# Expert tiles in three parts, with results stored in tile order and gathered per token

### Which function is being tuned?

```python
h = _layernorm(x) * (1 + ca) + sa
x = x + ga * attention(h)                      # 16 heads of 8, ALiBi, causal softmax
h = _layernorm(x) * (1 + cb) + sb
probs = softmax(h @ router_w.T)
top_w, top_idx = top_k(probs, 2)
top_w = softmax(top_w)
y_e = silu(h @ w1[e].T) @ w2[e].T * expert_scale[e]     # 128 -> 512 -> 128
x = x + gb * sum over the 2 chosen experts of top_w * y_e
```

### What was edited?

The tokens are sorted in three parts of 512, 1,024 and 512 tokens, with 15, 23 and 15 tiles, 53 in all. A tile's results are stored by a plain DMA in the tile's own order. When a part's tiles are stored, GpSimd gathers each token's two result rows by indirect DMAs, and the weight of the choice is applied at the join on VectorE, where before it was applied in the tile. Ahead of each scatter, and of each gather but those of the last part, GpSimd writes a 128x512 block of zeros and waits for it. The rows carry 128 values in place of 130, and each token's row is kept once in place of twice. The projection, norm and routing of the last 512 tokens move from ahead of the first tile into the tile loop. VectorE's work for routing stands behind its part of the last attention group, no longer at fixed steps within it.

```diff
+PARTS = [(0, TPC), (TPC, 3 * TPC), (3 * TPC, NT)]
+NPART = len(PARTS)
+PART_OF = [k for k, (n0, n1) in enumerate(PARTS) for n in range(n0, n1)]
+NTILES = [TOPK * (n1 - n0) + E - 1 for n0, n1 in PARTS]
+MOST = max(NTILES)
+BASE = [sum(NTILES[:k]) for k in range(NPART + 1)]
+TILES = BASE[NPART]
+TILE_PART = [k for k in range(NPART) for _ in range(NTILES[k])]
 DEEP = 4
-FAR = 14
-
-
-LATE_ROUTE = {1: 0, 3: 1, 4: 2, 5: 3, 6: 4, 8: 5}
-LATE_EXP = {2: 0, 7: 1}
-LATE_COUNT, LATE_PLACE = 7, 9
-JOIN_AT = {NTILE + 8: 0, NTILE + 10: 1}
+PAUSE = 512
+ROWS_DEEP, OUT_DEEP = 6, 8
+STORE_BEHIND = 6
+
+
+LATE_PROJECT, LATE_RESIDUAL, LATE_TOKENS, LATE_TURN, LATE_LOGITS, LATE_KEEP = 3, 4, 6, 7, 9, 10
+LATE_ROUTE = {10: 0, 12: 1, 13: 2, 14: 3, 15: 4, 21: 5}
+LATE_EXP = {11: 0, 16: 1}
+LATE_COUNT, LATE_PLACE = 16, {17: 0, 18: 1, 19: 2}
+JOIN_AT = {27: 0, 28: 1, 29: 2, 30: 3, 44: 4, 46: 5, 48: 6, 50: 7, 52: 8}
+STORE_AT = {36: 0}
+SEND_BREAK = 8
...
-            def load_results(c):
-                for k, n in tile_outs(NTILE * (c // 2 + 1)):
-                    sp.wait_ge(y_out[k], n)
-                src = y_dram[c * CW * TOPK:(c + 1) * CW * TOPK, :].rearrange("(n p k) c -> p n k c", p=P, k=TOPK)
-                if c >= 2:
-                    sp.wait_ge(joined, c - 1)
-                sp.dma_start(yfin[:, c % 2, :, :, :], src).then_inc(y_in[c % 2], 16)
-
-            def store_output(c):
-                sp.wait_ge(joined, c + 1)
-                sp.dma_start(o_v[:, c * TPC:(c + 1) * TPC, :], x_sb[:, c * TPC:(c + 1) * TPC, :]).then_inc(stored, 16)
+            def store_tile(j):
+
+                sp.wait_ge(yt_s, j + 1)
+                sp.dma_start(y_dram[j * P:(j + 1) * P, :], yt[:, j % OUT_DEEP, :]).then_inc(y_out[j % OUT_DEEP], 16)
+
+            def store_output(n0, n1):
+                sp.wait_ge(joined, n1)
+                sp.dma_start(o_v[:, n0:n1, :], x_sb[:, n0:n1, :]).then_inc(stored, 16)
 
             for j in range(TILES):
                 load_tile(j)
-                if j in JOIN_AT:
-                    load_results(JOIN_AT[j])
-            for c in range(2):
-                store_output(c)
-            for c in range(2, NC_):
-                load_results(c)
-            for c in range(2, NC_):
-                store_output(c)
-            sp.wait_ge(stored, 16 * NC_)
+                if j >= STORE_BEHIND:
+                    store_tile(j - STORE_BEHIND)
+                if j in STORE_AT:
+                    store_output(TPC * STORE_AT[j], TPC * (STORE_AT[j] + 1))
+            for j in range(TILES - STORE_BEHIND, TILES):
+                store_tile(j)
+            outputs = [(TPC, 2 * TPC), (2 * TPC, 3 * TPC), (3 * TPC, NT - 2), (NT - 2, NT)]
+            for n0, n1 in outputs:
+                store_output(n0, n1)
+            sp.wait_ge(stored, 16 * (len(STORE_AT) + len(outputs)))
...
-            pe.wait_ge(place_s, 1)
-            for i in range(TPC):
-                project(NC_ - 1, i)
-            turn_late(NC_ - 1)
+            pe.wait_ge(place_s, 2)
             turn_tile(0)
             for j in range(TILES):
                 if j + 1 < TILES:
@@ -835,10 +835,15 @@
                 up(j)
                 if j:
                     down(j - 1)
-                if j == 0:
+                if j == LATE_PROJECT:
+                    for i in range(TPC):
+                        project(NC_ - 1, i)
+                if j == LATE_TURN:
+                    turn_late(NC_ - 1)
+                if j == LATE_LOGITS:
                     logits(NC_ - 1)
                 if j == LATE_COUNT:
-                    count(1)
+                    count(NPART - 1)
...
                 dve.wait_ge(down_ps, j + 1)
-                if j >= FAR:
-                    dve.wait_ge(y_out[k], 16 * (j // FAR))
-                V.scalar_tensor_tensor(yt[:, k, :], b1[:, 2 + j % 2, 0:C], xt[:, k, C + 1:C + 2], gate[:, 1, :], ALU.mult, ALU.mult).then_inc(yt_s, 1)
-
-            def join(c):
-
-                dve.wait_ge(y_in[c % 2], 16 * (c // 2 + 1))
-                xc = x_sb[:, TPC * c:TPC * (c + 1), :]
-                step(V.tensor_tensor(xc, xc, yfin[:, c % 2, :, 0, :], ALU.add))
-                V.tensor_tensor(xc, xc, yfin[:, c % 2, :, 1, :], ALU.add).then_inc(joined, 1)
-
+                if j >= OUT_DEEP:
+                    dve.wait_ge(y_out[k], 16 * (j // OUT_DEEP))
+                V.tensor_tensor(yt[:, k, :], b1[:, 2 + j % 2, 0:C], gate[:, 1, :], ALU.mult).then_inc(yt_s, 1)
+
+            def join(n):
+
+                dve.wait_ge(y_in[n], 16 * TOPK)
+                step(V.scalar_tensor_tensor(x_sb[:, n, :], yfin[:, n, 0, :], weight[:, 0, n:n + 1], x_sb[:, n, :], ALU.mult, ALU.add))
+                V.scalar_tensor_tensor(x_sb[:, n, :], yfin[:, n, 1, :], weight[:, 1, n:n + 1], x_sb[:, n, :], ALU.mult, ALU.add).then_inc(joined, 1)
+
+            residual(0)
+            residual(1)
+            scale_tokens(0)
+            scale_tokens(1)
+            scale_sums(2)
+            add_sums(2)
+            keep_logits(0)
+            route(0, 0)
+            keep_logits(1)
+            for k in range(1, 5):
+                route(0, k)
+            residual(2)
+            place_part(0)
+            scale_tokens(2)
+            route(0, 5)
             for j in range(DEEP - 1):
                 stage(j)
-            norm(NC_ - 1)
-            residual(NC_ - 1)
-            scale_tokens(NC_ - 1)
+            keep_logits(2)
+            for k in range(5):
+                route(1, k)
+            place_part(1)
+            route(1, 5)
+            scale_sums(NC_ - 1)
+            add_sums(NC_ - 1)
...
+            def space_out():
+
+                own.inc(nc.gpsimd.memset(pause[:, :], 0.0))
+                own.wait()
+
+            def send(k, n):
+
+                for b in range(TOPK):
+                    space_out()
+                    nc.gpsimd.indirect_dma_start(slot_dram, bass.IndirectOffsetOnAxis(ap=spots[:, b, n:n + 1], axis=0), slots[:, n, :], None).then_inc(sent_in[k], 16)
+
+            def send_part(k):
+
+                n0, n1 = PARTS[k]
+                pool.wait_ge(xn_s, NC_ + n1 // TPC)
+                pool.wait_ge(blank_out, BLANKS)
                 pool.wait_ge(place_s, k + 1)
-                own.wait()
-                for n in range(HALFN * k, HALFN * (k + 1)):
+                for n in range(n0, n1):
+                    if k == 1 and n == n0 + SEND_BREAK // TOPK:
+                        deviation(NC_ - 1)
+                    send(k, n)
+
+            def gather_part(k):
+
+                for m, n_out in tile_outs(BASE[k + 1]):
+                    pool.wait_ge(y_out[m], n_out)
+                for n in range(*PARTS[k]):
                     for b in range(TOPK):
-                        nc.gpsimd.indirect_dma_start(slot_dram, bass.IndirectOffsetOnAxis(ap=spots[:, b, n:n + 1], axis=0), slots[:, n, b, :], None).then_inc(sent_in, 16)
+                        if k < NPART - 1:
+                            space_out()
+                        nc.gpsimd.indirect_dma_start(yfin[:, n, b, :], None, y_dram[0:BASE[k + 1] * P, :], bass.IndirectOffsetOnAxis(ap=spots[:, b, n:n + 1], axis=0)).then_inc(y_in[n], 16)
...
-            def return_tile(j):
-
-                k = j % FAR
-                pool.wait_ge(yt_s, j + 1)
-                nc.gpsimd.indirect_dma_start(y_dram, bass.IndirectOffsetOnAxis(ap=xt_u[:, k, C:C + 1], axis=0), yt[:, k, :], None).then_inc(y_out[k], 16)
-
-            deviation(NC_ - 1)
-            double(NC_ - 1)
-            for j in range(TILES):
-                if j == LATE_PLACE:
-                    send(1)
-                return_tile(j)
+            deviation(0)
+            deviation(1)
+            deviation(2)
+            send_part(0)
+            send_part(1)
+            gather_part(0)
+            send_part(2)
+            gather_part(1)
+            gather_part(2)
```

More of the change, by code:

```diff
@@ L149 @@
 SCALE_AT = [13, 14, 20, 21]
-TABLES_AT, EMPTY_AT, BLANK_AT = 5, [6, 7, 8, 9], [11, 20, 25]
+TABLES_AT, EMPTY_AT, BLANK_AT = 5, [6, 7, 8, 9], 11
+BLANKS = 16 * -(-(TOPK * NT + 3 * (E - 1)) // NT)
 BIAS_AT = [28, 30, 32, 34]
[L152 to L169, removed]
-DEEP = 4
-FAR = 14
-LATE_ROUTE = {1: 0, 3: 1, 4: 2, 5: 3, 6: 4, 8: 5}
-LATE_EXP = {2: 0, 7: 1}
-LATE_COUNT, LATE_PLACE = 7, 9
-JOIN_AT = {NTILE + 8: 0, NTILE + 10: 1}
+SCALED_AT, ADDED_AT = {5: 0, 12: 1}, {14: 0, 15: 1}
+PROJECT = {17: 0, 18: 1, 24: 2}
+TURN = {20: 0, 21: 1, 29: 2}
+LOGITS = {22: [0], 23: [1], 30: [2]}
+ROUTE_EXP = {23: (0, 0), 26: (0, 1), 31: (1, 0), 34: (1, 1)}
+COUNT = {25: 0, 34: 1}
+PARTS = [(0, TPC), (TPC, 3 * TPC), (3 * TPC, NT)]
[6 more added lines that the diff above has]
+TILE_PART = [k for k in range(NPART) for _ in range(NTILES[k])]
+DEEP = 4
+PAUSE = 512
[8 more added lines that the diff above has]
+SEND_BREAK = 8
 def take(e, s, n):
@@ L308, in build @@
         steps128 = sb("steps128", [P, E, E])
-        count_to = sb("count_to", [P, NTILE])
+        count_to = sb("count_to", [P, MOST])
```

(149 more changed lines are left out.)

81 lines of the change are left out of this document (21 added, 60 removed).

### What does the profiler show before the change?

How to read it: one execution, slowest core, us unless ns; L and a number is a source line. 1 busy time by engine, 2 the same in 40 slices (tenths; PEclk the granted TensorE clock), 3 DMA queues, 4 the chain that set the end, 5 groups by cost and what they waited for, 6 DMA issues and landing times.

```text
span 636.4 us, 14860 instructions
## 1 busy us (share of the span) xinstructions
PE 506.6 (80%) x5756; PEld 266.6 (42%) x5756; DVE 442.6 (70%) x677; ACT 396.3 (62%) x760; POOL 154.8 (24%) x250
## 2 busy tenths in 40 slices
PE   4657788899998999979999997979644886279991
PEld 2422232333433432423432432434212886279891
DVE  3789989899989989869989899586303264024532
ACT  4822456688887888768888887765622562035450
POOL 3410000001041114103031103051540135734451
PEclk9955899999999999979999999996857689569997
DMA  5691600000154013241000001000120244246863
GB/s 143 210 283 23 102 2 1 3 4 5 34 87 155 3 62 133 51 66 20 2 4 2 3 9 19 3 1 1 51 80 21 72 145 143 75 123 202 255 203 115
DMA packets 36627, 46.33 MB, mean 73 GB/s; under 512 B 6328, under 2 KB 27512, under 8 KB 36184
## 3 DMA queue, kind: packets, MB, share of 16 engines
q1 hardware_dynamic: 33728, 39.84, 23.5%
q0 software_dynamic: 2496, 5.15, 2.3%
q10 hardware_dynamic: 336, 0.42, 0.2%
HBM read 29.45 MB, written 15.74 MB: 71 GB/s over the span
## 4 chain that ended last, share of the span: by engine, by line
PE 44%; DVE 7%; issue 6%; ACT 6%; DMA 4%; another core or an unknown queue 2%; SPq 1%; POOL 1%; DVEq 0%; POOLq 0%; ACTq 0%
PE pv L705 14%; PE b L738 9%; PE b L812 6%; PE b L822 5%; ACT probs L1210 5%; PE b L677 4%; DVE part L966 2%; PE b L652 2%; DMA xt<-slot_scratch 1%; DMA y_scratch<-aug,xt 1%; DVE slots L866 1%; DMA sums_scratch<-raw 1%; ACT raw L1182 1%; PE b L803 1%
## 5 line engine op out<-in xcount | busy, mean ns | idle before, releaser
L1210 ACT ACTIVATE probs<-b 128x512 f32<-128x512 f32 (+1 forms) x576 | 298.6, 570 | 106.5 <-PE b L652 38.2
L966 DVE TENSOR_REDUCE part<-b 128x2 f32<-128x1024 f32 (+2 forms) x320 | 327.1, 1060 | 32.8 <-PE b L677 15.7
L705 PE MATMUL pv<-probs,v_cur 128*32 128x256 f32 (+1 forms) x2432 | 181.5, 380 | 2.8 <-issue 2.5
L738 PE MATMUL b<-aug 55*128 55x512 bf16 (+3 forms) x640 | 116.8, 362 | 37.4 <-ACT probs L1210 28.7
L677 PE MATMUL b<-aug 52*128 52x512 bf16 (+3 forms) x640 | 118.0, 369 | 22.3 <-DVE part L966 19.9
L738 PEld LDWEIGHTS b<-aug 55*128 55x128 bf16 x640 | 36.8, 94 | 154.2 <-ACT probs L1210 139.6
L705 PEld LDWEIGHTS pv<-probs,v_cur 128*32 128x32 f32 x2432 | 50.7, 110 | 72.4 <-issue 43.7
L812 PE MATMUL b<-hTt,aug 128*128 128x128 f32 x368 | 54.1, 295 | 11.0 <-issue 10.2
L822 PE MATMUL b<-aug,hst 128*128 128x128 f32 x368 | 53.0, 292 | 11.9 <-issue 9.9
L1092 DVE SCALAR_TENSOR_TENSOR aug<-b,xt,gate 128x128 f32<-128x128 f32 x46 | 16.1, 350 | 64.0 <-PE b L822 31.9
L1418 POOL DMA_INDIRECT y_scratch<-aug,xt x46 | 44.6, 970 | 63.0 <-DVE aug L1092 60.9
(11 more groups left out here) (152 smaller groups left out, 343.7 us busy)
## 6 DMA issues: line engine op xcount, KB each, us to landing
aug<-in_w1T SPq DMA_DIRECT2D x46, 256.0 KB
xt<-slot_scratch SPq DMA_DIRECT2D x46, 65.0 KB
aug<-q_scratch SPq DMA_DIRECT2D x6, 384.0 KB
aug<-k_scratch SPq DMA_DIRECT2D x6, 384.0 KB
slot_scratch<-slots SPq DMA_DIRECT2D x1, 2080.0 KB, 7.9
w2T_sb<-in_w2T SPq DMA_DIRECT2D x1, 2048.0 KB, 8.8
aug<-y_scratch SPq DMA_DIRECT2D x4, 512.0 KB
q_scratch<-pieces SPq DMA_DIRECT2D x4, 384.0 KB, 2.9
```

The costliest lines, as they stand in the source:

```text
L705: return mm(pv[32 * hh:32 * hh + 32, c0:c1], v_cur[:, kb, hh, :], probs[:, step_ % 2, hh, at_:at_ + c1 - c0], start=(kb == 0 and c0 == 0), ...
L738: done.append(mm(pair[half][:, at_:at_ + w], k_aug[g % 2][n, b, kb * P:kb * P + P], q_aug[g % 2][n, b, (j + 1) * CW - w:(j + 1) * CW], sta ...
L966: ins = nc.vector.tensor_reduce(dst, b1[:, slot:slot + 2, at_:at_ + w], AX.X, ALU.max)
L1210: nc.scalar.activation(probs[:, p % 2, hh, 0:w], b2[:, (n2 - 1) % RING2, 0:w], ACT.Exp).then_inc(exp_done, 1)
```

### What were the times without the change?

| what | value |
| --- | --- |
| time, median of 3 runs | 635.05 us (630.54 to 641.14) |
| profiled execution, its own time | 638.27 us |
| span of the profile | 636.4 us |
| mean granted TensorE clock | 0.892 of full speed |
| busy: TensorE, VectorE, ScalarE, GpSimd | 506.6, 442.6, 396.3, 154.8 us |
| TensorE busy in 540 to 550 and 550 to 560 us | 2.26 and 2.05 us of 10 each |
| TensorE busy in 570 to 580 us | 10.00 us of 10 |
| last return scatter issued | 624.57 us |

### What did the forecast say?

The prediction took the end of attention and the expert tiles to be bound by TensorE's chain and what starves it. 636 - 27 - 12 + 4 + 13 + 10 = 624, lowered to 614 us for smaller waits; range 596 to 634.

### Faster or slower?

Run time went down by 4.8%.

The changed kernel takes 603.52 us (median of 4 runs; 634.73 us before, beside it), a ratio of 0.9524 with a 95% interval of 0.9464 to 0.9585. One of the four, at 613.39 us, fell in a slower state at a lower granted clock (0.931), and the ratio leaves it out. The profiled execution took 603.54 us with a span of 601.7 us, and the mean granted clock of TensorE rose from 0.892 to 0.948. TensorE's busy time hardly changed (505.1 us, 506.6 before), although it multiplies seven more tiles: what went is waiting, and work at the lower clock.

The account below looks back on a forecast made before the run.

Parts of the forecast that it names:

- the density of the scatters: End of attention and expert tiles: scatters 1.26 us apart starve the engines; return scatters 1.90 us apart do not stall TensorE.
- the last 512 tokens' projection and norm: Between attention's last copy and the first tile: moving them into the tile loop saves about 12 us, some 4 return.
- the stalls at the end of attention and in the tiles: ScalarE's and TensorE's waits during the two series of 16 scatters: 14 + 15 us, say 27 gained by memset spacing.
- both of TensorE's waits: In the tiles: waits of 8.91 and 6.54 us, placed while GpSimd issues the second 16 row scatters.
- Attention's end: Last attention steps: ScalarE stands still three times during the first 16 row scatters, about 14 us in all.
- The seven more tiles: Expert tile loop: seven added tiles at 1.90 us each cost 13 us.
- The cost of the end: After the tiles: per-token gathers in place of bulk loads, less the loads and large joins that go, net +10 us.
- smaller waits: Same stretch: bulk count, routing eight token tiles at once and low clock after stalls should shrink, taking 624 to 614.
- The opposite case: Scatters stall the engines at any spacing and the stalls stay, giving about 651 us; slower was given 0.09.

### Why was the prediction right, and where its sum was off?

The forecast was 614 us with a range of 596 to 634; the kernel took 603.52 us, against 634.73 before.

**The main cause.** While GpSimd issues indirect DMAs back to back, about 1.25 us apart, ScalarE and VectorE come late to what TensorE has finished, in single waits of up to 14.4 us; at 1.76 us apart they do not. The changed kernel holds to the wider interval by a 0.54 us memset ahead of each one that runs beside other engines' work. With all those memsets taken away it took 652.97 us, so they are worth 49 us in it: 22 us at the scatters (625.40 us without those alone) and 26 us at the gathers (629.88 us without those alone). Without them the new order of work is 15.7 us slower than the kernel before (637.29 us beside it).

**But spacing alone is not the gain.** Put into the kernel before, ahead of its 32 row scatters alone, the same memsets gave 8.6 us (627.71 us, 636.29 beside it). Attention ended 15.8 us sooner, but then TensorE waited 15.1 us for the second half's rows, because the spaced scatters took longer than the tiles that were left to run beside them, and the return scatters held up behind those went out close together in their turn. Three parts give that time: the last part's scatters are out by 536.3 us, and its first tile's products start at about 548 us (14 tiles back from the last in the trace). No run changes the number of parts alone, so this is read from the trace. The two measures worked together: 15.7 us lost with the order alone, 8.6 us won with the spacing alone, 31 us won with both. The kernel before with its return scatters spaced too was not tried.

**Steps that held.**
- That it is the density of the scatters that keeps the engines waiting, and not scatters as such: the prediction took it from a stretch of the kernel before in which return scatters go out every 1.90 us and TensorE does not stall. It is borne out above, and gathers do it too.
- That the last 512 tokens' projection and norm between attention and the first tile cost about 12 us, less 4 that return: putting them back there, with GpSimd's part of the norm early, cost 12.4 us (615.94 us), and the trace of the changed kernel has 11.5 us less between attention's end and the first products. The net was 12.4 where the prediction had 8. Of the 12.4 us, 2.6 lie ahead of attention's end, so how much of the 4 us came back is not settled.

**Steps that were off.**
- That a memset ahead of each scatter removes most of the stalls at the end of attention and in the tiles, 27 us. It is right for the first: attention's 14.5 us went with the memsets put into the kernel before. For the tiles it held only together with the three parts; the prediction took it for a gain of the spacing, and the kernel before with spacing showed a 15.1 us wait in its place. Besides, the prediction put both of TensorE's waits there (8.91 and 6.54 us) beside the second half's scatters. The second, from 554.84 us on, lies behind the last of them (issued at 549.89), beside return scatters that had queued up and went out 1.26 us apart, and memsets ahead of the row scatters do not space those.
- Attention's end moved by 23.7 us and not by 14: the prediction saw only the waits during the scatters. With the memsets put into the kernel before it moved by 15.8 us. Some 8 us more came otherwise, most of it from 420 to 440 us, where in the kernel before TensorE had stood behind VectorE's scaling of a token chunk (5.21 us, 1.12 us after) and then ran at 0.52 of its clock. That scaling is not shown to be the cause: in the changed kernel with no memsets at all it took 1.11 us, and the clock in 430 to 440 us was still 0.56.
- The seven more tiles were put at 13 us, 1.90 us each. Tiles that nothing held up follow each other at 1.90 us in the changed kernel too (572.02 to 573.92), but no run isolates the cost; from the first to the last tile's products the time fell by 5.0 us in spite of them.
- The cost of the end was +5.6 us and not +10. The interval was estimated at 2.1 us, and it is 1.76, so the middle part's 16 gathers took 28 us and not 34.
- The 10 us taken off for "smaller waits" had no row behind them. They brought the forecast nearer by covering gains that were missed, and that was luck.
- The opposite case, stalls at any spacing and 651 us, did not come. The changed kernel without any memsets, 652.97 us, came out at about that figure, but because the DMAs were dense.

**What stays open.** With the memsets ahead of the gathers taken away, ScalarE began 12.4 us after TensorE's products had ended, while TensorE went on 0.10 us after ScalarE: so it is the way from TensorE to the others that is held up, or TensorE's own completion, whose time the profile models. Which of the two, and what the indirect DMAs block there, was not separated. Nor was it tried whether the memset's time or the wait behind it does the work, or where between 1.26 and 1.76 us the harm begins. What makes the 8 us from 420 to 440 us is open as well. The Trainium skill, in "Perfetto Trace Analysis", section "DMA Instruction — SWDGE (GPSIMD)", says that the end of such an instruction in a profile is the end of making descriptors and not of moving data. This trace agrees: the last gather is 0.94 us long on GpSimd, and 2.54 us pass from its start to its landing. An issue that looks finished is therefore no sign that what it set off is over.

### What carries over to other kernels?

Look at what the other engines do while GpSimd issues indirect DMAs: if a consumer starts microseconds after its producer's end and the profile names no releaser, try spacing the DMAs, and check that what they feed can wait for the longer series. Cut the work so that each series of scatters or gathers has a series of tiles to run beside that is longer than itself. The last series, with no tiles beside it, was left dense here; spacing it was not tried.

### What did the runs show of the hardware?

- Indirect DMAs 1.25 to 1.26 us apart delay what goes from TensorE to ScalarE and VectorE (single waits up to 14.4 us with no memset at all, 11.7 us in the kernel before), and not what goes from ScalarE to TensorE (0.10 us). Scatters to DRAM and gathers from it do so alike. At 1.76 us and more no such wait appears in the changed kernel's trace. From the start of the last issue in a dense series it took 3.5 to 4.5 us until the work held up went on (469.53 to 473.00 and 556.21 to 560.68 in the kernel before, 590.36 to 594.38 with dense gathers).
- The harm is not for want of bandwidth: in 456 to 474 us of the kernel before, where ScalarE waits three times beside dense scatters, all DMA moved 49 GB/s on average; in the changed kernel's spaced stretch, 475 to 491 us, it moved 194 GB/s without a wait of that sort.
- Four token scalings on VectorE took 5.21 us beside GpSimd's products (5.20 us with the scatters of the kernel before spaced), and 1.12 us without them in the changed kernel.
